# A 128-step oscillator scan on one core: the second stage's cubic by Horner's rule ahead of tanh's low part

## The chip, the cores and the metric

The kernel runs on one core of a Trainium2 chip. The metric is the device time in microseconds (us) of one execution; the median of several executions is compared.

## The reference

Three layers follow each other: a scan over 128 time steps of a FitzHugh-Nagumo network (8 sequences, 256 units), whose trace of q goes through a causal attention, then a small masked attention and a feed-forward layer. The scan takes most of the time, and the change is in it:

```python
def _derivative(q, p, drive, coupling, bias):
    i_couple = jnp.tanh(q) @ coupling.T
    dq = q - q ** 3 / 3.0 - p + drive + i_couple + bias
    dp = EPSILON * (q + ALPHA - BETA * p)
    return (dq, dp)

dq1, dp1 = _derivative(q, p, drive, coupling, bias)
dq2, dp2 = _derivative(q + 0.5 * DT * dq1, p + 0.5 * DT * dp1, drive, coupling, bias)
dq3, dp3 = _derivative(q + 0.5 * DT * dq2, p + 0.5 * DT * dp2, drive, coupling, bias)
dq4, dp4 = _derivative(q + DT * dq3, p + DT * dp3, drive, coupling, bias)
q_next = q + DT / 6.0 * (dq1 + 2 * dq2 + 2 * dq3 + dq4)
```

q and p are clipped after each step. Every stage needs the tanh of the stage before through a 256 x 256 product, so nothing of one step can run beside the next.

## The kernel before, in words

State is kept as 128 partitions by 16 columns (two halves of the 256 units by 8 sequences). A step is written as four stages, numbered 0 to 3 in the code (first to fourth here). In each, TensorE sums into one PSUM bank (state[0] to state[3]): products of the coupling matrix with a high and a low float16 part of tanh, and products with scaled identity matrices (`add`) that bring in the drive, p, q and the cube. The high part of tanh is that of a guess of the state (hi23 or hi41), so its products can run early; the low part th_lo (`low_tanh`, L794) is the true tanh, written by ScalarE to PSUM (`tanh`, L536), less the guess's. So a stage goes: ScalarE tanh, VectorE th_lo, TensorE `low_products`, a semaphore coupled[s], next tanh.

The cube goes the same way: cube_hi (`cube_high`, L797) is a float16 cube of the guess, and a low part comes from the true state. `cube_low` (L802) makes it with one tensor_tensor_scan over 16 columns of three elements each: out = factor * previous + addend, with factors 0, 1, q and addends q squared (`squared`, ScalarE, L540), a constant and -cube_hi (`less_cube`, ScalarE, L549). The third element of each group is the cube less cube_hi. For the second stage, factor1 is in SBUF and holds q2 as its third element; the other two stages' factors are in PSUM.

Order is that of the program on each engine, with semaphores between the engines; an instruction that waits holds all that stand behind it on its engine. VectorE opens the second stage with two subtractions of one difference: L847 writes q_act to PSUM for ScalarE, L848 writes q2 into factor1 and raises q2_ready. Then come q_lo, r2_q, th_lo, the scan, guess41, two sums of p and the cube_hi of guess41, whose square ScalarE makes (`guess_squared(1, ...)`, L592) ahead of the third stage's tanh (L595). In the third stage VectorE makes q_both = 2 q3 + q2, r3_q, a sum of p, p_guess and both_lo, and ScalarE less_cube(1) (L598) and both_hi (L600) ahead of the fourth stage's tanh (L603). TensorE's part of the second stage ends with the low products and then the cube's low part (L1159 to L1162).

GpSimd (L484 to L506) makes x_step and back each step (back waits for q2_ready), in eight of every 16 steps of seven chunks a part of the drive's conversion (two steps of each chunk its low part, `drive_low`, L464), and from step 34 the low part of a slice of the feed-forward weights (`weights_low`, L470). SP's queue issues the loads of those weights, each behind a wait on p_lo_ready.

Of the kernel before, what the change touches and what calls it, by code (L numbers as in the profile page):

```python
# [81 lines left out]
def fhn_attention_ffn(nc, x_feat, x_tok, cond_feat, cond_row, coupling_t, bias, wq_t, wk_t, wv_t,  # L82
                      wo, gamma, beta, wq2_t, wk2_t, wv2_e, wo2, w_gate_up_t, w_down_t, out):
    with ExitStack() as ctx:
        def sb(name, shape, dt=F32):
            return ctx.enter_context(nc.sbuf_tensor(name, shape, dt))

        def sem(name):
            return ctx.enter_context(nc.semaphore(name))
# [75 lines left out]

        factor1 = sb("factor1", [P, COLS, 3])
        factor2 = psum[:, 1, 0:3 * COLS].rearrange("p (n k) -> p n k", k=3)
        q2 = factor1[:, :, 2]
        factor3 = psum[:, 2, 0:3 * COLS].rearrange("p (n k) -> p n k", k=3)
# [117 lines left out]
        cube_hi_ready = [sem(f"cube_hi_ready{i}") for i in range(2)]  # L287
        cube_lo_ready = [sem(f"cube_lo_ready{i}") for i in range(3)]
        q_both_ready = sem("q_both_ready")
        both_hi_ready = sem("both_hi_ready")  # L290
        both_lo_ready = sem("both_lo_ready")
# [226 lines left out]
        def _(act):  # L518
# [20 lines left out]
            def squared(s, of):  # L539
                nc.scalar.activation((square[:, :], addend[:, 0, :, 0], addend[:, 0, :, 0], addend[:, 1, :, 0])[s], of,  # L540
                                     ACT.Square, scale=(by_cube0, by_cube, by_cube, by_cube3)[s]).then_inc(square_ready[s], 1)

            def guess_squared(i, of):
                nc.scalar.activation(guess_square[:, i, :], of, ACT.Square,  # L544
                                     scale=(by_cube, by_guess)[i]).then_inc(guess_square_ready, 1)

            def less_cube(i, now):
                act.wait_ge(cube_hi_ready[i], now)
                nc.scalar.activation(addend[:, i, :, 2], cube_hi[:, i, :], ACT.Copy, scale=-1.0)  # L549

            def short(s, of):
                nc.scalar.activation(q_16[:, s, :], of, ACT.Copy, scale=1.0 / SHORT_UNIT).then_inc(q_16_ready[s], 1)  # L552
# [6 lines left out]
            for now in range(1, T + 1):  # L559
# [20 lines left out]
                if now > 1:  # L580
                    act.wait_ge(clip_ready, now - 1)
                nc.scalar.activation(q_16[:, 0, :], q3, ACT.Copy,
                                     scale=1.0 / (3.0 * SHORT_UNIT)).then_inc(q_16_ready[0], 1)
                less_cube(0, now)

                act.wait_ge(act_ready, now)
                tanh(1, q_act)
                squared(1, q_act)
                act.wait_ge(r2_ready, now)
                short(1, r2_q[:, :])  # L590
                act.wait_ge(guess41_ready, now)
                guess_squared(1, guess41[:, :])  # L592

                act.wait_ge(coupled[1], now)
                tanh(2, state[1])  # L595
                squared(2, state[1])
                nc.scalar.activation(hi41[:, :], guess41[:, :], ACT.Tanh, scale=down_third).then_inc(hi41_ready, 1)
                less_cube(1, now)  # L598
                act.wait_ge(q_both_ready, now)
                nc.scalar.activation(both_hi[:, :], q_both[:, :], ACT.Copy, scale=1.0 / SHORT_UNIT).then_inc(both_hi_ready, 1)  # L600

# [136 lines left out]
        def _(dve):  # L738
            stt = nc.vector.scalar_tensor_tensor

            for factor in (factor1[:, :, :], factor2, factor3):
                nc.vector.memset(factor[:, :, 0], 0.0)
                nc.vector.memset(factor[:, :, 1], 1.0)
            for i in range(2):
                nc.vector.memset(addend[:, i, :, 1], -(1.0 + i) * HALF_H / SHORT_UNIT).then_inc(factors_set, 1)
# [26 lines left out]
            nc.vector.tensor_scalar(unit[:, :], unit_of[:, :], cscale[:, 1:2], None, ALU.mult).then_inc(unit_done, 1)  # L772
            nc.vector.tensor_scalar(down_by[:, :], down_of[:, :], cscale[0:1, 0:1], None, ALU.mult).then_inc(down_by_done, 1)
            dve.wait_ge(cond_in, 16)
            dve.wait_ge(unit_done, 1)
# [24 lines left out]
            def cube_low(s, factor, now):  # L800
                dve.wait_ge(square_ready[s], now)
                nc.vector.tensor_tensor_scan(cubes[:, s - 1, :, :].rearrange("p n k -> p (n k)"),  # L802
                                             factor.rearrange("p n k -> p (n k)"),
                                             addend[:, s // 3, :, :].rearrange("p n k -> p (n k)"), 0.0, ALU.mult,
                                             ALU.add).then_inc(cube_lo_ready[s - 1], 1)

            def low_p(now):
# [21 lines left out]
            for now in range(1, T + 1):  # L829
# [17 lines left out]
                nc.vector.tensor_tensor(q_act, state[0], poly[:, :], ALU.subtract).then_inc(act_ready, 1)  # L847
                nc.vector.tensor_tensor(q2, state[0], poly[:, :], ALU.subtract).then_inc(q2_ready, 1)  # L848
                dve.wait_ge(q_16_ready[0], now)
                axpy(q_lo[:, :], q3, 1.0 / (3.0 * SHORT_UNIT), q_16[:, 0, :], ALU.subtract).then_inc(q_lo_ready, 1)  # L850
                dve.wait_ge(q2_ready, now)
                axpy(r2_q[:, :], q3, -BACK / 3.0, q2).then_inc(r2_ready, 1)
                if now == 1:
# [4 lines left out]
                low_tanh(1, hi23, now)  # L858
                if now == 1:
                    dve.wait_ge(factors_set, 2)  # L860
                cube_low(1, factor1[:, :, :], now)
                axpy(guess41[:, :], q2, 6.0, q3, ALU.subtract).then_inc(guess41_ready, 1)
                axpy(p_sum1[:, :], q3, NEXT_Q[0] / 3.0, p_kept[:, :]).then_inc(booked[0], 1)
                dve.wait_ge(booked[0], 2 * now - 1)
                axpy(p_sum2[:, :], q2, NEXT_Q[1], p_sum1[:, :]).then_inc(booked[0], 1)
                dve.wait_ge(guess_square_ready, 2 * now)
                cube_high(1, guess41[:, :])

# [3 lines left out]
                dve.wait_ge(booked[0], 2 * now)  # L872
                axpy(r3_q[:, :], r2_q[:, :], -BACK, state[1]).then_inc(r3_ready, 1)
                axpy(p_sum3[:, :], state[1], NEXT_Q[2], p_sum2[:, :]).then_inc(booked[1], 1)
                if now < T:
                    dve.wait_ge(booked[1], now)
                    axpy(p_guess[:, :], guess41[:, :], NEXT_Q[3] / 3.0, p_sum3[:, :]).then_inc(p_guess_ready, 1)
                dve.wait_ge(both_hi_ready, now)
                axpy(both_lo[:, :], q_both[:, :], 1.0 / SHORT_UNIT, both_hi[:, :], ALU.subtract).then_inc(both_lo_ready, 1)

# [208 lines left out]
        def _(pe):  # L1089
# [14 lines left out]
            def add(s, which, moving, stop=False):  # L1104
                return mm(state[s], diag[:, which, :], moving, start=False, stop=stop)  # L1105
# [18 lines left out]
            def cube_low_of(i):  # L1124
                return cubes[:, i, :, 2]

            pe.wait_ge(hi41_ready, 1)
            for now in range(1, T + 1):
# [28 lines left out]
                add(1, PLUS, q_lo[:, :])  # L1157
                add(1, PLUS, q_16[:, 0, :])
                pe.wait_ge(lo_ready[1], now)  # L1159
                low_products(1, c_hi, th_lo[:, 1, :])  # L1160
                pe.wait_ge(cube_lo_ready[0], now)
                add(1, MINUS, cube_low_of(0), True).then_inc(coupled[1], 1)  # L1162

# [302 lines left out]
```

## Time and profile before

| | |
|---|---|
| median of 3 executions | 593.28 us (589.59 to 593.28) |
| the profiled execution | 590.03 us, its span 588.2 us |
| TensorE busy | 540.8 us (92%), 13399 matmuls |
| VectorE busy | 530.1 us (90%) |
| ScalarE busy | 421.5 us (72%) |
| GpSimd busy | 119.6 us (20%) |

Busy times of instructions that overlap on their engine are counted once, and an instruction's time can hold a wait for a neighbour; a busy share near 90% therefore doesn't say that an engine could take no more. The rows further below come from the same execution. In them L789 is the helper `axpy`, so the tiles tell which instruction it is; "factor" is factor1 and "q" q_16; names that differ only by a number share one name (p_sum, guess, r_q, th_lo).

### The profile page before, as it was taken

What the parts mean: (1) busy time and instruction counts of PE and PEld (TensorE: products, weight loads), DVE (VectorE), ACT (ScalarE), POOL (GpSimd) and SP (SyncE); (2) the same over time, 40 slices, a digit from 0 to 9 for tenths busy, and PEclk for the clock granted to TensorE, in tenths of its full rate; (3) what the DMA queues carried; (4) which work ended last, traced back from release to release, by engine and by line L of the source; (5) the groups of instructions that cost most, each with busy time, mean ns of one, the idle gap of its engine ahead of it and who ended that gap; (6) DMA issues with size and microseconds to landing.
All of it is one profiled execution on the core that took longest, in us unless ns stands there. A gap on an engine that the chain in (4) does not pass through costs nothing.

```text
span 588.2 us, 34452 instructions
## 1 busy us (share of the span) xinstructions
PE 540.8 (92%) x13399; PEld 488.5 (83%) x13399; DVE 530.1 (90%) x3825; ACT 421.5 (72%) x2782; POOL 119.6 (20%) x450
## 2 busy tenths in 40 slices
PE   3999999999999999999999999999999999998997
PEld 2888888888888888888888888888888886887897
DVE  7999999999999999999999999999999987756775
ACT  3777777777777777777777777777777774356553
POOL 8211121113212321232123212321111113000000
PEclk9999999999999999999999999999999999989999
DMA  5000000000000111100000000000000000000002
GB/s 169 22 22 22 22 22 23 22 22 22 23 22 22 41 40 40 40 4 4 4 4 6 4 3 5 4 4 4 6 4 4 4 4 1 0 1 2 1 1 71
DMA packets 6531, 10.95 MB, mean 19 GB/s; under 512 B 1744, under 2 KB 3040, under 8 KB 6368
## 3 DMA queue, kind: packets, MB, share of 16 engines
q1 hardware_dynamic: 6368, 8.76, 4.9%
q8 instruction: 105, 1.72, 1.2%
q14 instruction: 58, 0.48, 0.2%
HBM read 7.70 MB, written 1.05 MB: 15 GB/s over the span
## 4 chain that ended last, share of the span: by engine, by line
DVE 79%; PE 16%; issue 3%; ACT 1%; DMA 0%; DVEq 0%
DVE cubes L802 12%; DVE th_lo L794 10%; DVE p_sum L789 8%; DVE cube_hi L797 6%; DVE guess L789 5%; DVE r_q L789 5%; DVE p L813 4%; DVE psum L847 4%; DVE p_lo L789 4%; DVE p_guess L789 4%; DVE trace L813 3%; DVE poly L844 3%; DVE curve L834 2%; PE psum L1356 2%; PE psum L1358 2%
## 5 line engine op out<-in xcount | busy, mean ns | idle before, releaser
L1101 PE MATMUL psum<-hi,c_lo 128*128 128x8 f16 x2048 | 156.0, 171 | 2.5 <-DVE c_lo L784 2.5
L1101 PE MATMUL psum<-hi,c_hi 128*128 128x8 f16 x2048 | 155.8, 171 | 0.0
L1101 PE MATMUL psum<-th_lo,c_hi 128*128 128x8 f16 x2048 | 133.6, 173 | 0.5 <-issue 0.4
L1101 PEld LDWEIGHTS psum<-hi,c_lo 128*128 128x128 f16 x2048 | 125.7, 106 | 2.6 <-DVE c_lo L784 2.6
L1105 PE MATMUL psum<-resid,km 128*128 128x16 f16 x1024 | 109.0, 183 | 20.2 <-DVE p_lo L789 2.1
L1105 PE MATMUL psum<-q,km 128*128 128x16 f16 x768 | 111.5, 190 | 12.4 <-DVE q_lo L789 0.5
L1101 PEld LDWEIGHTS psum<-hi,c_hi 128*128 128x128 f16 x2048 | 121.6, 104 | 0.0
L536 ACT ACTIVATE psum<-psum 128x16 f32<-128x16 f32 x512 | 85.9, 168 | 48.1 <-PE psum L1105 35.1
L1105 PE MATMUL psum<-p_hi,km 128*128 128x16 f16 x896 | 113.2, 182 | 0.0
L1105 PE MATMUL psum<-p_lo,km 128*128 128x16 f16 x896 | 113.1, 182 | 0.0
L1101 PEld LDWEIGHTS psum<-th_lo,c_hi 128*128 128x128 f16 x2048 | 94.8, 106 | 12.9 <-issue 0.4
L496 POOL TENSOR_TENSOR back<-x_step,factor 128x16 f32<-128x16 f32 x127 | 28.6, 225 | 358.3 <-DVE factor L848 358.2
L1105 PE MATMUL psum<-cubes,km 128*128 128x16 f16 x512 | 98.6, 193 | 0.1
L1105 PEld LDWEIGHTS psum<-resid,km 128*128 128x128 f16 x1024 | 67.2, 106 | 30.8 <-DVE p_lo L789 27.0
L1105 PE MATMUL psum<-cube_hi,km 128*128 128x16 f16 x512 | 92.6, 181 | 0.0
L794 DVE TENSOR_TENSOR th_lo<-psum,hi 128x16 f16<-128x16 f32 x512 | 88.4, 173 | 0.4 <-ACT psum L536 0.4
L1105 PEld LDWEIGHTS psum<-q,km 128*128 128x128 f16 x768 | 67.4, 105 | 25.4 <-ACT q L552 23.4
L544 ACT ACTIVATE guess_square<-guess 128x16 f32<-128x16 f32 x255 | 55.2, 217 | 29.5 <-DVE guess L789 26.2
L1105 PEld LDWEIGHTS psum<-p_hi,km 128*128 128x128 f16 x896 | 74.0, 104 | 0.0
L540 ACT ACTIVATE addend<-psum 128x16 f32<-128x16 f32 x384 | 74.0, 193 | 0.0
L1105 PEld LDWEIGHTS psum<-p_lo,km 128*128 128x128 f16 x896 | 73.8, 104 | 0.0
L802 DVE TENSOR_TENSOR_SCAN cubes<-psum,addend 128x48 f16<-128x48 f32 x256 | 65.2, 254 | 0.0
(210 smaller groups left out, 1728.7 us busy)
## 6 DMA issues: line engine op xcount, KB each, us to landing
w_ffn<-in_w_gate_up_t SPq DMA_DIRECT2D x8, 256.0 KB, 2.7
w_ffn<-in_w_down_t SPq DMA_DIRECT2D x4, 256.0 KB, 2.9
xt<-in_x_tok SPq DMA_DIRECT2D x4, 256.0 KB, 3.0
hm<-in_cond_row SPq DMA_DIRECT2D x4, 256.0 KB, 4.1
out_y<-xt SPq DMA_DIRECT2D x8, 128.0 KB, 1.7
qtok<-in_x_feat SPq DMA_DIRECT2D x1, 896.0 KB, 4.9
ct<-in_coupling_t SPq DMA_DIRECT2D x1, 256.0 KB, 2.8
wqt<-in_wq_t SPq DMA_DIRECT2D x1, 256.0 KB, 5.1
```

What stands on the lines that cost most here:

```text
L496: nc.gpsimd.tensor_tensor(back[:, :], x_step[:, :], q2, ALU.subtract).then_inc(back_ready, 1)
L536: nc.scalar.activation(th, of, ACT.Tanh, scale=(down_third, down, down, down_twice)[s]).then_inc(tanh_ready[s], 1)
L540: nc.scalar.activation((square[:, :], addend[:, 0, :, 0], addend[:, 0, :, 0], addend[:, 1, :, 0])[s], of, ACT.Square, scale=(by_cube0, by_ ...
L544: nc.scalar.activation(guess_square[:, i, :], of, ACT.Square, scale=(by_cube, by_guess)[i]).then_inc(guess_square_ready, 1)
L789: return stt(out=dst, in0=a, scalar=scalar, in1=b, op0=ALU.mult, op1=op1)
L794: nc.vector.tensor_tensor(th_lo[:, s % 2, :], th, hi[:, :], ALU.subtract).then_inc(lo_ready[s], 1)
L797: stt(out=cube_hi[:, i, :], in0=guess_square[:, i, :], scalar=HALF_H / SHORT_UNIT / (1, 3)[i], in1=of, op0=ALU.subtract, op1=ALU.mult).the ...
L802: nc.vector.tensor_tensor_scan(cubes[:, s - 1, :, :].rearrange("p n k -> p (n k)"), factor.rearrange("p n k -> p (n k)"), addend[:, s // 3 ...
L813: return stt(out=dst, in0=raw, scalar=unit[:, low:low + 1], in1=high[:, :], op0=ALU.max, op1=ALU.min)
L847: nc.vector.tensor_tensor(q_act, state[0], poly[:, :], ALU.subtract).then_inc(act_ready, 1)
L1101: return mm(state[s][:, m * B:(m + 1) * B], part[:, k, m * P:(m + 1) * P], moving[:, k * B:(k + 1) * B], start=start, stop=stop)
L1105: return mm(state[s], diag[:, which, :], moving, start=False, stop=stop)
```

## The change

The second stage's cubic is written by Horner's rule. The subtraction of L848 writes q2 three times (48 columns, factor1 now four elements to a column: 0, q2, q2, q2); the addends (horner) are a scale, zero and a constant for the first three elements and -cube_hi for the fourth, copied by a new ScalarE instruction (less_cube_first). The scan has 64 elements for 48, no longer needs q2's square, which ScalarE no longer makes, and stands ahead of th_lo on VectorE. r2_q moves behind th_lo. On TensorE the cube's low part is added ahead of the low products, which now raise coupled[1].

Three more things move. ScalarE makes both_hi in the second stage, from 3 q2. guess41's square moves behind the third stage's tanh and square. Its cube_hi on VectorE moves from ahead of the third stage's th_lo to behind r3_q; both_lo now stands ahead of p_guess. At the start, one memset and one scaling (horner's first element) are added on VectorE.

```diff
@@ -163,9 +163,11 @@
         poly = sb("poly", [P, COLS])
 
 
-        factor1 = sb("factor1", [P, COLS, 3])
+        factor1 = sb("factor1", [P, COLS, 4])
+        horner = sb("horner", [P, COLS, 4])
+        cubes1 = sb("cubes1", [P, COLS, 4], F16)
         factor2 = psum[:, 1, 0:3 * COLS].rearrange("p (n k) -> p n k", k=3)
-        q2 = factor1[:, :, 2]
+        q2 = factor1[:, :, 3]
         factor3 = psum[:, 2, 0:3 * COLS].rearrange("p (n k) -> p n k", k=3)
         addend = sb("addend", [P, 2, COLS, 3])
         cubes = sb("cubes", [P, 3, COLS, 3], F16)
@@ -286,8 +288,8 @@
         guess_square_ready = sem("guess_square_ready")
         cube_hi_ready = [sem(f"cube_hi_ready{i}") for i in range(2)]
         cube_lo_ready = [sem(f"cube_lo_ready{i}") for i in range(3)]
+        less_cube_ready = sem("less_cube_ready")
         q_both_ready = sem("q_both_ready")
-        both_hi_ready = sem("both_hi_ready")
         both_lo_ready = sem("both_lo_ready")
         p_guess_ready = sem("p_guess_ready")
         p_next_ready = sem("p_next_ready")
@@ -548,6 +550,10 @@
                 act.wait_ge(cube_hi_ready[i], now)
                 nc.scalar.activation(addend[:, i, :, 2], cube_hi[:, i, :], ACT.Copy, scale=-1.0)
 
+            def less_cube_first(now):
+                act.wait_ge(cube_hi_ready[0], now)
+                nc.scalar.activation(horner[:, :, 3], cube_hi[:, 0, :], ACT.Copy, scale=-1.0).then_inc(less_cube_ready, 1)
+
             def short(s, of):
                 nc.scalar.activation(q_16[:, s, :], of, ACT.Copy, scale=1.0 / SHORT_UNIT).then_inc(q_16_ready[s], 1)
 
@@ -581,23 +587,23 @@
                     act.wait_ge(clip_ready, now - 1)
                 nc.scalar.activation(q_16[:, 0, :], q3, ACT.Copy,
                                      scale=1.0 / (3.0 * SHORT_UNIT)).then_inc(q_16_ready[0], 1)
-                less_cube(0, now)
+                less_cube_first(now)
 
                 act.wait_ge(act_ready, now)
                 tanh(1, q_act)
-                squared(1, q_act)
+                less_cube(0, now)
+                act.wait_ge(q2_ready, now)
+                nc.scalar.activation(both_hi[:, :], q2, ACT.Copy, scale=3.0 / SHORT_UNIT)
                 act.wait_ge(r2_ready, now)
                 short(1, r2_q[:, :])
-                act.wait_ge(guess41_ready, now)
-                guess_squared(1, guess41[:, :])
 
                 act.wait_ge(coupled[1], now)
                 tanh(2, state[1])
                 squared(2, state[1])
+                act.wait_ge(guess41_ready, now)
+                guess_squared(1, guess41[:, :])
                 nc.scalar.activation(hi41[:, :], guess41[:, :], ACT.Tanh, scale=down_third).then_inc(hi41_ready, 1)
                 less_cube(1, now)
-                act.wait_ge(q_both_ready, now)
-                nc.scalar.activation(both_hi[:, :], q_both[:, :], ACT.Copy, scale=1.0 / SHORT_UNIT).then_inc(both_hi_ready, 1)
 
                 act.wait_ge(coupled[2], now)
                 tanh(3, state[2])
@@ -738,9 +744,12 @@
         def _(dve):
             stt = nc.vector.scalar_tensor_tensor
 
-            for factor in (factor1[:, :, :], factor2, factor3):
+            for factor in (factor2, factor3):
                 nc.vector.memset(factor[:, :, 0], 0.0)
                 nc.vector.memset(factor[:, :, 1], 1.0)
+            nc.vector.memset(factor1[:, :, 0], 0.0)
+            nc.vector.memset(horner[:, :, 1], 0.0)
+            nc.vector.memset(horner[:, :, 2], -HALF_H / SHORT_UNIT)
             for i in range(2):
                 nc.vector.memset(addend[:, i, :, 1], -(1.0 + i) * HALF_H / SHORT_UNIT).then_inc(factors_set, 1)
             dve.wait_ge(consts, 1)
@@ -771,6 +780,8 @@
             dve.wait_ge(unit_of_done, len(BOUNDS) + len(DOWN_OF))
             nc.vector.tensor_scalar(unit[:, :], unit_of[:, :], cscale[:, 1:2], None, ALU.mult).then_inc(unit_done, 1)
             nc.vector.tensor_scalar(down_by[:, :], down_of[:, :], cscale[0:1, 0:1], None, ALU.mult).then_inc(down_by_done, 1)
+            nc.vector.tensor_scalar(horner[:, :, 0], cscale[:, 0:1].to_broadcast([P, COLS]), cscale[:, 0:1],
+                                    SIXTH_H / SHORT_UNIT * (0.5 / STATE_UNIT) ** 2, ALU.mult, ALU.mult).then_inc(factors_set, 1)
             dve.wait_ge(cond_in, 16)
             dve.wait_ge(unit_done, 1)
             nc.vector.tensor_scalar(q0[:, :], cf[:, :], unit[:, ONE:ONE + 1], None, ALU.mult).then_inc(q0_ready, 1)
@@ -803,6 +814,14 @@
                                              factor.rearrange("p n k -> p (n k)"),
                                              addend[:, s // 3, :, :].rearrange("p n k -> p (n k)"), 0.0, ALU.mult,
                                              ALU.add).then_inc(cube_lo_ready[s - 1], 1)
+
+            def cube_low_first(now):
+                dve.wait_ge(less_cube_ready, now)
+                dve.wait_ge(q2_ready, now)
+                nc.vector.tensor_tensor_scan(cubes1[:, :, :].rearrange("p n k -> p (n k)"),
+                                             factor1[:, :, :].rearrange("p n k -> p (n k)"),
+                                             horner[:, :, :].rearrange("p n k -> p (n k)"), 0.0, ALU.mult,
+                                             ALU.add).then_inc(cube_lo_ready[0], 1)
 
             def low_p(now):
                 dve.wait_ge(p_ready, now)
@@ -845,38 +864,38 @@
                 dve.wait_ge(poly_ready, now)
                 dve.wait_ge(coupled[0], now)
                 nc.vector.tensor_tensor(q_act, state[0], poly[:, :], ALU.subtract).then_inc(act_ready, 1)
-                nc.vector.tensor_tensor(q2, state[0], poly[:, :], ALU.subtract).then_inc(q2_ready, 1)
+                nc.vector.tensor_tensor(factor1[:, :, 1:4], state[0][:, :, None].to_broadcast([P, COLS, 3]),
+                                        poly[:, :, None].to_broadcast([P, COLS, 3]), ALU.subtract).then_inc(q2_ready, 1)
                 dve.wait_ge(q_16_ready[0], now)
                 axpy(q_lo[:, :], q3, 1.0 / (3.0 * SHORT_UNIT), q_16[:, 0, :], ALU.subtract).then_inc(q_lo_ready, 1)
-                dve.wait_ge(q2_ready, now)
-                axpy(r2_q[:, :], q3, -BACK / 3.0, q2).then_inc(r2_ready, 1)
+                if now == 1:
+                    dve.wait_ge(factors_set, 3)
+                cube_low_first(now)
                 if now == 1:
                     nc.vector.tensor_scalar(c2_lo, c_lo[:, :, :], 2.0, None, ALU.mult).then_inc(c_twice, 1)
                     for high, which in ((q_high, HIGH), (p_high, P_HIGH)):
                         nc.vector.tensor_copy(high[:, :], unit[:, which:which + 1].to_broadcast([P, COLS]))
 
                 low_tanh(1, hi23, now)
-                if now == 1:
-                    dve.wait_ge(factors_set, 2)
-                cube_low(1, factor1[:, :, :], now)
+                axpy(r2_q[:, :], q3, -BACK / 3.0, q2).then_inc(r2_ready, 1)
                 axpy(guess41[:, :], q2, 6.0, q3, ALU.subtract).then_inc(guess41_ready, 1)
                 axpy(p_sum1[:, :], q3, NEXT_Q[0] / 3.0, p_kept[:, :]).then_inc(booked[0], 1)
                 dve.wait_ge(booked[0], 2 * now - 1)
                 axpy(p_sum2[:, :], q2, NEXT_Q[1], p_sum1[:, :]).then_inc(booked[0], 1)
-                dve.wait_ge(guess_square_ready, 2 * now)
-                cube_high(1, guess41[:, :])
 
                 low_tanh(2, hi23, now)
                 cube_low(2, factor2, now)
                 axpy(q_both[:, :], state[1], 2.0, q2).then_inc(q_both_ready, 1)
                 dve.wait_ge(booked[0], 2 * now)
                 axpy(r3_q[:, :], r2_q[:, :], -BACK, state[1]).then_inc(r3_ready, 1)
+                dve.wait_ge(guess_square_ready, 2 * now)
+                cube_high(1, guess41[:, :])
                 axpy(p_sum3[:, :], state[1], NEXT_Q[2], p_sum2[:, :]).then_inc(booked[1], 1)
+                dve.wait_ge(q_both_ready, now)
+                axpy(both_lo[:, :], q_both[:, :], 1.0 / SHORT_UNIT, both_hi[:, :], ALU.subtract).then_inc(both_lo_ready, 1)
                 if now < T:
                     dve.wait_ge(booked[1], now)
                     axpy(p_guess[:, :], guess41[:, :], NEXT_Q[3] / 3.0, p_sum3[:, :]).then_inc(p_guess_ready, 1)
-                dve.wait_ge(both_hi_ready, now)
-                axpy(both_lo[:, :], q_both[:, :], 1.0 / SHORT_UNIT, both_hi[:, :], ALU.subtract).then_inc(both_lo_ready, 1)
 
                 low_tanh(3, hi41, now)
                 cube_low(3, factor3, now)
@@ -1122,7 +1141,7 @@
                 return last
 
             def cube_low_of(i):
-                return cubes[:, i, :, 2]
+                return cubes[:, i, :, 2] if i else cubes1[:, :, 3]
 
             pe.wait_ge(hi41_ready, 1)
             for now in range(1, T + 1):
@@ -1156,10 +1175,10 @@
                 add(1, Q_ONCE, q_16[:, 0, :])
                 add(1, PLUS, q_lo[:, :])
                 add(1, PLUS, q_16[:, 0, :])
+                pe.wait_ge(cube_lo_ready[0], now)
+                add(1, MINUS, cube_low_of(0))
                 pe.wait_ge(lo_ready[1], now)
-                low_products(1, c_hi, th_lo[:, 1, :])
-                pe.wait_ge(cube_lo_ready[0], now)
-                add(1, MINUS, cube_low_of(0), True).then_inc(coupled[1], 1)
+                low_products(1, c_hi, th_lo[:, 1, :], True).then_inc(coupled[1], 1)
 
                 high_products(2, hi23)
                 slope(2, now)
```

## Rows read from the trace of the kernel before

**Rows 1.** The page's chain of the work that ended last: shares of the span by engine.

```profile
DVE 79%; PE 16%; issue 3%; ACT 1%; DMA 0%; DVEq 0%
```

**Rows 2.** Line 847 alone: count, duration ns min/median/max, first and last start.

```profile
L847 DVE TENSOR_TENSOR psum<-psum,poly x128: 182/182/183, 10.9 to 478.2; 128x16 f32<-128x16 f32 x128
```

**Rows 3.** Timeline of VectorE, one step: start us, us, engine, line, operation, out<-in.

```profile
176.25 0.18 DVE L847 TENSOR_TENSOR psum<-psum,poly 128x16 f32<-128x16 f32 x1
176.34 0.17 DVE L848 TENSOR_TENSOR factor<-psum,poly 128x16 f32<-128x16 f32 x1
...
176.55 0.18 DVE L789 SCALAR_TENSOR_TENSOR r_q<-trace,factor 128x16 f32<-128x16 f32 x1
176.67 0.17 DVE L794 TENSOR_TENSOR th_lo<-psum,hi 128x16 f16<-128x16 f32 x1
176.77 0.26 DVE L802 TENSOR_TENSOR_SCAN cubes<-factor,addend 128x48 f16<-128x48 f32 x1
176.94 0.24 DVE L789 SCALAR_TENSOR_TENSOR guess<-factor,trace 128x16 f32<-128x16 f32 x1
...
177.47 0.18 DVE L797 SCALAR_TENSOR_TENSOR cube_hi<-guess_square,guess 128x16 f16<-128x16 f32 x1
177.56 0.17 DVE L794 TENSOR_TENSOR th_lo<-psum,hi 128x16 f16<-128x16 f32 x1
177.66 0.26 DVE L802 TENSOR_TENSOR_SCAN cubes<-psum,addend 128x48 f16<-128x48 f32 x1
177.83 0.15 DVE L789 SCALAR_TENSOR_TENSOR q_both<-psum,factor 128x16 f32<-128x16 f32 x1
177.89 0.16 DVE L789 SCALAR_TENSOR_TENSOR r_q<-r_q,psum 128x16 f32<-128x16 f32 x1
177.97 0.17 DVE L789 SCALAR_TENSOR_TENSOR p_sum<-psum,p_sum 128x16 f32<-128x16 f32 x1
...
179.91 0.18 DVE L847 TENSOR_TENSOR psum<-psum,poly 128x16 f32<-128x16 f32 x1
```

**Rows 4.** Timeline of ScalarE, the same step (in brackets: idle before, and releaser).

```profile
177.22 0.22 ACT L544 ACTIVATE guess_square<-guess 128x16 f32<-128x16 f32 x1 [0.24 <-DVE guess L789]
177.35 0.17 ACT L536 ACTIVATE psum<-psum 128x16 f32<-128x16 f32 x1
...
177.68 0.23 ACT L549 ACTIVATE addend<-cube_hi 128x16 f32<-128x16 f16 x1
...
178.22 0.17 ACT L536 ACTIVATE psum<-psum 128x16 f32<-128x16 f32 x1
...
178.36 0.22 ACT L552 ACTIVATE q<-r_q 128x16 f16<-128x16 f32 x1
178.47 0.21 ACT L555 ACTIVATE p_hi<-p_guess 128x16 f16<-128x16 f32 x1
```

**Rows 5.** Timeline of TensorE's matmuls, the same step.

```profile
176.90 0.28 PE L1101 MATMUL psum<-th_lo,c_hi 128*128 128x8 f16 x4
177.08 0.21 PE L1105 MATMUL psum<-cubes,km 128*128 128x16 f16 x1
...
177.97 0.21 PE L1105 MATMUL psum<-cubes,km 128*128 128x16 f16 x1
```

**Rows 6.** Timeline of GpSimd, the same step.

```profile
176.66 0.22 POOL L496 TENSOR_TENSOR back<-x_step,factor 128x16 f32<-128x16 f32 x1 [2.95 <-DVE factor L848]
176.84 0.32 POOL L473 TENSOR_TENSOR w_lo<-w_ffn,w_hi 128x64 fp32r<-128x64 f32 x1
```

**Rows 7.** Groups by line and shape, VectorE, 0 to 14 us: busy us, mean ns.

```profile
L789 DVE SCALAR_TENSOR_TENSOR resid<-xn,resid 128x128 f16<-128x128 f32 x1 | 0.3, 293 | 0.0
```

**Rows 8.** Timeline of VectorE, a step with the drive's low part on GpSimd.

```profile
209.20 0.18 DVE L847 TENSOR_TENSOR psum<-psum,poly 128x16 f32<-128x16 f32 x1
...
209.89 0.35 DVE L789 SCALAR_TENSOR_TENSOR guess<-factor,trace 128x16 f32<-128x16 f32 x1
```

**Rows 9.** Timeline of ScalarE, that step.

```profile
210.40 0.17 ACT L536 ACTIVATE psum<-psum 128x16 f32<-128x16 f32 x1
```

## The prediction

> **What bounds the kernel now.** I read the chain of waits first, and it names VectorE for 79% of the span [rows 1]. That share must not be taken as "VectorE has too much to do". The 128 steps of the scan take most of the time: the instruction of line 847 opens the second stage of every step, first at 10.9 and last at 478.2 us, so 127 steps take 467.3 us, 3.68 us each [rows 2]. Within one step I read the timelines of the engines side by side, for the step that opens at S = 176.25 and ends at 179.91 (3.66 us) [rows 3 to 6]. The reader is to see four rounds of the same relay: ScalarE's tanh, VectorE's low part th_lo, TensorE's products, then the next tanh. All times below are us after S.
>
> Second stage, now: tanh2 (the tanh that opens the third stage) is at 1.10, and two things release it. TensorE adds the cube's low part at 0.83, because the scan L802 runs from 0.52 to 0.78, behind th_lo at 0.42; it ends at 1.04 [rows 3, 5]. A matmul's end comes 0.04 ahead of its tanh: the third stage's last one ends at 178.18, and tanh3 follows at 178.22 [rows 4, 5]. So tanh2 could be at 1.08. It is at 1.10 because the guess's square at 0.97 is ahead of it on ScalarE, and the next instruction there comes 0.13 later [rows 4]. Third stage, now: th_lo at 1.31 (0.20 behind tanh2, a little held by cube_hi ahead of it at 1.22), its scan at 1.41, TensorE's last add at 1.72, tanh3 at 1.97, which is 0.87 behind tanh2 [rows 3 to 5].
>
> GpSimd is idle most of the step, but it touches VectorE. The guess at 0.69 takes 0.24 and ends at 177.18, 0.02 behind the weights' subtraction on GpSimd, which ran from 176.84 to 177.16 [rows 3, 6]. Its neighbours q_both and r_q take 0.15 and 0.16 [rows 3]. An operation with two SBUF inputs that starts behind such a GpSimd operation is held until that one is done.
>
> **The wide subtraction and the longer scan.** The subtraction of line 848 now writes 48 columns for 16. VectorE takes 0.293 for 128 columns [rows 7] and 0.17 for 16 [rows 3], 1.1 ns a column; so 32 more cost 0.034 and it runs from 0.09 to 0.295. The bounds are nothing and the 0.08 by which a 48-column scan holds VectorE longer than a 16-column subtraction (0.17 against 0.09) [rows 3]; I take 0.034 as it is the same kind of work. The scan needs q2; r_q, which waits for q2 today, starts 0.04 behind its end [rows 3], so the scan starts at 0.33. Its 48 columns take 0.26, 0.085 above 16 columns of a plain operation [rows 3]; taking off the 16 columns at 1.1 ns gives 2.1 ns a column, so 64 columns take 0.29 and hold VectorE 0.17 + 0.033 = 0.205. Its other wait, the copy of -cube_hi, is work that already stood in this place on ScalarE in the step before and is done well ahead.
>
> So th_lo of this stage starts at 0.535 in place of 0.42. This is the price of putting the cubic ahead. TensorE's low products follow 0.23 later, as now (0.42 to 0.65), at 0.765; the four take 0.28 [rows 3, 5] and now come last, to 1.045; tanh2 at 1.085. The cube's add waits for the scan's end at 0.62 and is hidden ahead of them, while TensorE waits for th_lo. What the scan had cost behind th_lo it now costs ahead of it: 0.015 won against 1.10, no more.
>
> **ScalarE in the second stage.** The square of q2 goes, and the copy of -cube_hi is made twice: one for one. The high part of q2 + 2 q3 is now 3 q2, an instruction moved from the third stage into a gap (q2 is ready at 0.33; tanh2 at 1.085). Its cost is nothing, and it would show only if ScalarE were late there. The short of r2 waits for r_q, which now stands behind th_lo, at 0.63 to 0.80; the short is at about 0.84 and clears tanh2 by more than 0.13. Its reader on TensorE stands behind some 15 small matmuls of the third stage.
>
> **The cube_hi of the guess, moved.** This is where I expect the loss. Ahead of th_lo it cost some hundredths. Now it stands behind th_lo, the scan, q_both and r_q of the third stage. From tanh2 = T: th_lo T + 0.20, scan 0.10 later, q_both 0.17, r_q 0.065, and the next issue 0.08 [rows 3]: cube_hi at T + 0.615, done at T + 0.785. ScalarE's copy less_cube(1) waits for it, and behind that copy in the same queue stands tanh3. A copy starts 0.035 after cube_hi's end (177.65 to 177.68) [rows 3, 4], at T + 0.82. The next instruction comes 0.11 later by the pair at 178.36 and 178.47, or 0.13 by the square and tanh2 [rows 4]; I take 0.115, near the pair that begins with a plain copy. So tanh3 is at T + 0.935 at the earliest, while TensorE would release it at T + 0.20 + 0.10 + 0.26 + 0.05 + 0.21 + 0.04 = T + 0.86 [rows 3 to 5]. The guess's square itself, behind tanh2 now, is done by T + 0.37 and holds nobody. tanh3 then stands at 1.085 + 0.935 = 2.02 against 1.97: 0.05 lost a step. Behind tanh3, the short of r3, p's high part and the last low part keep their distances: p_guess ends near T + 1.08, before its reader.
>
> **GpSimd.** It is released by the same wide subtraction, 0.034 later, and its result is read at the step's end. No transfer is moved: the loads wait on p_lo alone. Open is who is held when VectorE is first: the new scan is already running (from 0.33) when GpSimd's first operation is due (0.41 today, 0.44 then), and the rows show only the other order, the guess behind GpSimd's subtraction [rows 3, 6]. The Trainium skill, SBUF — State Buffer, section "Who interferes with whom", says that a VectorE instruction with two SBUF inputs and a GpSimd instruction that reads SBUF exclude each other, and that the order of issue decides which one blocks. By that rule the scan holds GpSimd back and the sum below stands; if all of GpSimd's work only shifts by 0.034, the first rival's sum holds. The trace agrees with the half that rows 3 and 6 show, VectorE blocked.
>
> **The sum.** 127 steps by 0.05 are 6.4 us. In the 14 steps in which GpSimd splits the drive's low part (two for each of seven chunks), the guess takes 0.35 and tanh2 comes at 1.20 (209.20 to 210.40) [rows 8, 9]; the square is out of its way then, which gives back 14 by 0.1, 1.4 us. The start gains a memset and a small scaling, under 0.3 by the widest row there [rows 7]; I take 0.1. Together +5.1 us. The profiled execution took 590.03 (588.2 span and 1.83 around it), so 595.1 on its scale. It lies 3.25 below the median of the three runs shown (593.28; the lowest is 589.59); I take some way between the two scales and forecast 596.5.
>
> **Rivals.** *r_q is caught by GpSimd.* The weights' subtraction starts at 0.59 today [rows 6], so at 0.62, and r_q at 0.63. If it counts as second, it ends at 0.96, the short goes to 1.00 and tanh2 to 1.115; in steps with the drive's low part (0.43 long) to 1.21 or more. That is 0.03 in 80 steps, 2.4 us, and the 1.4 us not given back: 599 on the profile's scale, 602 on the other. For it speaks the guess in rows 3; against it, that the new scan runs before GpSimd starts and may hold its first operation back, and the weights with it; then r_q is first and the guess, off the path now, is caught.
>
> *Faster after all.* If cube_hi is done in time for less_cube(1) to clear tanh3, TensorE sets tanh3 again: 1.085 + 0.86 = 1.945, 0.025 ahead of today. 127 of these are 3.2 us, with the 1.4 us 585.4 on the profile's scale (0.8% faster). It decides from the point at which less_cube(1) starts before T + 0.745, so cube_hi 0.075 earlier than I place it. For it: VectorE's distances behind th_lo are taken from one step. Against it: they repeat in all four stages.
>
> *No net change.* The wide subtraction and the scan's columns could be nearly free (bound: 0.067 less), which takes tanh2 to 1.02 and cancels the loss: 590, or 593 by the median. Against it speaks the rate of both kinds of work in the rows.
>
> **Numbers.** My forecast has a chance of 0.55, alone 592.5 to 600; r_q caught 0.22; faster after all 0.13; no net change 0.10. A change under 1% is about what a measurement of this kernel can't tell from none. Of my forecast (0.9%, near that bound) 0.33 falls within 1% and 0.22 above it; r_q caught gives 0.20 slower and 0.02 within; the faster case 0.06 faster and 0.07 within; no net change 0.09 within and 0.01 slower. That is 0.06 faster, 0.51 within, 0.43 slower. The range for 8 in 10 is 588 to 604: it takes in the caught r_q and the no-change case, and leaves out most of the faster one.
>
> **What will show it.** Right: line 847 to tanh2 near 1.085, th_lo near 0.535 behind a scan of 0.29; tanh2 to tanh3 0.92 to 0.95 with less_cube(1) ending its wait on cube_hi just ahead of tanh3; a step of 3.70. Wrong: a low product before 0.70; tanh3 following TensorE's last matmul by 0.04; r_q of 0.3 us, which is the first rival.

## The result, and the profile after

The changed kernel takes 607.82 us (605.72 to 610.32) against 591.65 for the one before: 2.8% slower, ratio 1.0277 with an interval of 1.0219 to 1.0335. The forecast, 596.5 and most likely within 1%, had the sign of its own sum right and the size wrong by a factor of three: the profiled execution took 605.72 against 590.03, 15.7 more, where the sum had 5.1.

All of it is in the 128 steps of the scan. The line that opens the second stage is 866 now; its row, with count, durations and first and last start, answers to [rows 2]:

```profile
L866 DVE TENSOR_TENSOR psum<-psum,poly x128: 182/182/183, 11.0 to 494.1; 128x16 f32<-128x16 f32 x128
```

127 steps take 483.1 us, 3.804 each against 3.680: 0.124 a step, 15.8 us. The chain of waits still names VectorE first, but for 69% against 79% [rows 1], and ScalarE is in it now:

```profile
DVE 69%; PE 17%; ACT 8%; issue 5%; DMA 0%; DVEq 0%
```

One step that answers to [rows 3], VectorE's timeline, from S = 182.50 to 186.28 (3.78 us):

```profile
182.50 0.18 DVE L866 TENSOR_TENSOR psum<-psum,poly 128x16 f32<-128x16 f32 x1
182.59 0.20 DVE L867 TENSOR_TENSOR factor<-psum,poly 128x48 f32<-128x48 f32 x1
182.71 0.17 DVE L800 SCALAR_TENSOR_TENSOR q_lo<-trace,q 128x16 f16<-128x16 f32 x1
182.90 0.29 DVE L821 TENSOR_TENSOR_SCAN cubes<-factor,horner 128x64 f16<-128x64 f32 x1
183.10 0.15 DVE L805 TENSOR_TENSOR th_lo<-psum,hi 128x16 f16<-128x16 f32 x1
183.17 0.18 DVE L800 SCALAR_TENSOR_TENSOR r_q<-trace,factor 128x16 f32<-128x16 f32 x1
183.26 0.30 DVE L800 SCALAR_TENSOR_TENSOR guess<-factor,trace 128x16 f32<-128x16 f32 x1
...
183.82 0.17 DVE L805 TENSOR_TENSOR th_lo<-psum,hi 128x16 f16<-128x16 f32 x1
183.93 0.26 DVE L813 TENSOR_TENSOR_SCAN cubes<-psum,addend 128x48 f16<-128x48 f32 x1
184.10 0.15 DVE L800 SCALAR_TENSOR_TENSOR q_both<-psum,factor 128x16 f32<-128x16 f32 x1
184.17 0.16 DVE L800 SCALAR_TENSOR_TENSOR r_q<-r_q,psum 128x16 f32<-128x16 f32 x1
184.25 0.17 DVE L808 SCALAR_TENSOR_TENSOR cube_hi<-guess_square,guess 128x16 f16<-128x16 f32 x1
...
186.28 0.18 DVE L866 TENSOR_TENSOR psum<-psum,poly 128x16 f32<-128x16 f32 x1
```

ScalarE's timeline of the same step, which answers to [rows 4]: L538 is the tanh, L555 the copy of -cube_hi that the long scan waits for, L558 the short of r2, L551 less_cube, L542 the square.

```profile
182.42 0.21 ACT L555 ACTIVATE horner<-cube_hi 128x16 f32<-128x16 f16 x1
...
183.38 0.21 ACT L558 ACTIVATE q<-r_q 128x16 f16<-128x16 f32 x1 [0.25 <-DVE r_q L800]
183.62 0.17 ACT L538 ACTIVATE psum<-psum 128x16 f32<-128x16 f32 x1
...
184.45 0.22 ACT L551 ACTIVATE addend<-cube_hi 128x16 f32<-128x16 f16 x1 [0.36 <-DVE cube_hi L808]
184.57 0.17 ACT L538 ACTIVATE psum<-psum 128x16 f32<-128x16 f32 x1
184.63 0.22 ACT L542 ACTIVATE addend<-psum 128x16 f32<-128x16 f32 x1
...
185.44 0.17 ACT L538 ACTIVATE psum<-psum 128x16 f32<-128x16 f32 x1 [0.27 <-PE psum L1124]
```

And TensorE's, which answers to [rows 5]:

```profile
183.25 0.21 PE L1124 MATMUL psum<-cubes,km 128*128 128x16 f16 x1
183.31 0.28 PE L1120 MATMUL psum<-th_lo,c_hi 128*128 128x8 f16 x4
...
184.24 0.21 PE L1124 MATMUL psum<-cubes,km 128*128 128x16 f16 x1
```

Read against the forecast, in us after S or between two events:

| | before | forecast | after |
|---|---|---|---|
| the second stage's scan starts | 0.52 | 0.33 | 0.40 |
| its th_lo starts | 0.42 | 0.535 | 0.60 |
| tanh2 | 1.10 | 1.085 | 1.12 |
| tanh2 to tanh3 | 0.87 | 0.935 | 0.95 |
| tanh3 to the next step | 1.69 | 1.69 | 1.71 |
| step | 3.66 | 3.71 | 3.78 |

The loss of the third stage is there as told: TensorE's last add ends at 184.45, yet tanh3 starts only at 184.57, 0.12 behind the start of the copy less_cube(1), which had waited 0.36 for cube_hi. In ScalarE's waits this row is new (us in total, times, longest):

```profile
ACT addend L551 <- DVE cube_hi L808: 47.0, 127, 0.5
```

The surprise is the scan: the copy is done at 182.63 and q2 at 182.79, and the scan starts at 182.90, not at 182.83. One more row, the instructions of line 820 in this step alone, tells what stands between. Line 820 is `dve.wait_ge(q2_ready, now)`, and it is an instruction of VectorE's queue:

```profile
L820 DVEq EVENT_SEMAPHORE  x1: 21/21/21, 182.8 to 182.8; - x1
```

### The profile page after: what moved, and what is told of

Its sections match the earlier page's. It is cut to its first block, busy times and chain, and to the rows that moved or that the text cites. A ratio compares the mean times of both kernels' runs of the same rounds, so it can differ in the third digit from the quotient of the medians.

```text
span 603.9 us, 34581 instructions
## 1 busy us (share of the span) xinstructions
PE 540.2 (89%) x13399; PEld 483.3 (80%) x13399; DVE 536.1 (89%) x3827; ACT 397.6 (66%) x2782; POOL 129.4 (21%) x450
## 3 DMA queue, kind: packets, MB, share of 16 engines
HBM read 7.70 MB, written 1.05 MB: 14 GB/s over the span
## 4 chain that ended last, share of the span: by engine, by line
DVE 69%; PE 17%; ACT 8%; issue 5%; DMA 0%; DVEq 0%
DVE th_lo L805 10%; DVE cubes L813 8%; DVE cubes L821 6%; DVE guess L800 5%; ACT addend L551 5%; DVE p_sum L800 4%; DVE p L832 4%; DVE psum L866 4%; DVE cube_hi L808 4%; DVE p_lo L800 4%; DVE r_q L800 3%; DVE trace L832 3%; DVE poly L863 3%; ACT psum L538 3%; DVE factor L867 2%
## 5 line engine op out<-in xcount | busy, mean ns | idle before, releaser
L538 ACT ACTIVATE psum<-psum 128x16 f32<-128x16 f32 x512 | 86.7, 169 | 55.1 <-PE psum L1124 39.1
L498 POOL TENSOR_TENSOR back<-x_step,factor 128x16 f32<-128x16 f32 x127 | 34.4, 271 | 364.3 <-DVE factor L867 364.2
L1124 PE MATMUL psum<-cubes,km 128*128 128x16 f16 x512 | 100.5, 196 | 7.2 <-DVE cubes L821 0.9
L805 DVE TENSOR_TENSOR th_lo<-psum,hi 128x16 f16<-128x16 f32 x512 | 85.9, 168 | 11.3 <-ACT psum L538 0.2
L551 ACT ACTIVATE addend<-cube_hi 128x16 f32<-128x16 f16 x256 | 56.1, 219 | 47.3 <-DVE cube_hi L808 47.3
L558 ACT ACTIVATE q<-r_q 128x16 f16<-128x16 f32 x256 | 55.2, 216 | 34.1 <-DVE r_q L800 34.1
L1124 PEld LDWEIGHTS psum<-cubes,km 128*128 128x128 f16 x512 | 53.3, 104 | 20.4 <-DVE cubes L821 20.2
```

Source lines behind the costliest of these rows:

```text
L498: nc.gpsimd.tensor_tensor(back[:, :], x_step[:, :], q2, ALU.subtract).then_inc(back_ready, 1)
L538: nc.scalar.activation(th, of, ACT.Tanh, scale=(down_third, down, down, down_twice)[s]).then_inc(tanh_ready[s], 1)
L805: nc.vector.tensor_tensor(th_lo[:, s % 2, :], th, hi[:, :], ALU.subtract).then_inc(lo_ready[s], 1)
```

## The experiments

My theory after the traces: the wait for q2 costs 0.065 because it is the second of two ahead of one operation; less_cube(1) ahead of tanh3 costs 0.08; ScalarE, crowded behind it, some 0.015 in the fourth stage. The first four kernels ran on one chip with 591.89 for the kernel before, the last three on another with 591.81.

**The order of the two waits.** The changed kernel with

```diff
-                dve.wait_ge(less_cube_ready, now)
                 dve.wait_ge(q2_ready, now)
+                dve.wait_ge(less_cube_ready, now)
                 nc.vector.tensor_tensor_scan(cubes1[:, :, :].rearrange("p n k -> p (n k)"),
```

> The changed kernel with one edit: ahead of the long scan VectorE waits for q2 first and for the copy of -cube_hi second. Theory: of two waits, the second became an instruction of its own (a semaphore event at 0.33 us after line 866, with the scan only 0.064 behind it); if that one is the wait that is long satisfied, the scan starts at 0.33 in place of 0.39, th_lo at 0.535, tanh2 at 1.055 in place of 1.12, and a typical step takes 3.715 in place of 3.78: 8.2 us in 127 steps, 599.6 us. If it is GpSimd's first operation that the running scan holds back, that operation shrinks from 0.27 towards 0.23. Rival: the scan starts late because of what a scan needs itself (data just written, q_lo ahead of it); then nothing moves, 607.8.

598.77 us, ratio 1.0121 (1.0073 to 1.0169): 9 us back. VectorE's timeline of a step from 179.38:

```profile
179.38 0.18 DVE L866 TENSOR_TENSOR psum<-psum,poly 128x16 f32<-128x16 f32 x1
179.47 0.20 DVE L867 TENSOR_TENSOR factor<-psum,poly 128x48 f32<-128x48 f32 x1
179.58 0.17 DVE L800 SCALAR_TENSOR_TENSOR q_lo<-trace,q 128x16 f16<-128x16 f32 x1
179.70 0.29 DVE L821 TENSOR_TENSOR_SCAN cubes<-factor,horner 128x64 f16<-128x64 f32 x1
179.91 0.15 DVE L805 TENSOR_TENSOR th_lo<-psum,hi 128x16 f16<-128x16 f32 x1
```

The scan is at 0.32 and th_lo at 0.53, where the forecast had put them. Line 820, now the wait for the copy, is still the one that is an instruction of its own; it passes at 179.5, while the subtraction runs. The rival, a cost of the scan itself, falls: the same scan with the same data started earlier. What is left is 0.03 from q2's end to the scan, no more than r_q took behind q2 with its one wait [rows 3]; the wait that is satisfied early shows no cost.

**cube_hi two places up.** The changed kernel with

```diff
                 low_tanh(2, hi23, now)
                 cube_low(2, factor2, now)
+                dve.wait_ge(guess_square_ready, 2 * now)
+                cube_high(1, guess41[:, :])
                 axpy(q_both[:, :], state[1], 2.0, q2).then_inc(q_both_ready, 1)
...
                 axpy(r3_q[:, :], r2_q[:, :], -BACK, state[1]).then_inc(r3_ready, 1)
-                dve.wait_ge(guess_square_ready, 2 * now)
-                cube_high(1, guess41[:, :])
```

> The changed kernel with one edit: the cube_hi of guess41 stands right behind the third stage's scan, two places up, ahead of q_both and r3_q. Theory: less_cube(1), which waits for it, holds tanh3; with cube_hi 0.15 earlier the copy clears ScalarE ahead of tanh3, tanh2 to tanh3 goes from 0.95 to 0.865, and the fourth stage's square is no longer crowded (tanh3 to the next tanh 0.863 to 0.847). Step 3.685 in place of 3.78, 12 us, 595.6. Rival: TensorE's run of matmuls sets tanh3, or r3_q, now later, takes the copy's place; then 0.93 or more between the two tanhs and at most 3 us.

594.14 us, ratio 1.0030 (1.0000 to 1.0059): 13.7 back. ScalarE's timeline:

```profile
178.89 0.17 ACT L538 ACTIVATE psum<-psum 128x16 f32<-128x16 f32 x1
...
179.55 0.22 ACT L551 ACTIVATE addend<-cube_hi 128x16 f32<-128x16 f16 x1 [0.19 <-DVE cube_hi L808]
179.75 0.17 ACT L538 ACTIVATE psum<-psum 128x16 f32<-128x16 f32 x1
179.83 0.19 ACT L542 ACTIVATE addend<-psum 128x16 f32<-128x16 f32 x1
...
180.59 0.17 ACT L538 ACTIVATE psum<-psum 128x16 f32<-128x16 f32 x1 [0.22 <-PE psum L1124]
```

The copy now clears 0.20 ahead of tanh3; tanh2 to tanh3 is 0.86. The square behind tanh3 takes 0.19 where it took 0.22, and tanh3 to the next tanh is 0.84 where it was 0.87: that is the crowding, and it goes with its cause. So the place of one 0.17 us instruction was worth 12 to 14 us, more than the order of the two waits.

**Both.** The two edits together.

> Both edits, the order of the two waits and the place of cube_hi. Theory: they are in different stages and add up: a step of 3.62, 587.5 us, about 0.7% under the kernel before. Rival: the gain of the second stage runs into TensorE's matmuls of the third, which then start th_lo's products late; 592 or more.

586.49 us, ratio 0.9893 (0.9831 to 0.9955): 1.1% faster than the kernel before, 21 us under the changed kernel. The single gains, 9.1 and 13.7, nearly add up, to more than the 16 that the change had lost, so the rest of the change gains. 127 steps take 3.630 each:

```profile
L866 DVE TENSOR_TENSOR psum<-psum,poly x128: 182/182/183, 11.0 to 472.0; 128x16 f32<-128x16 f32 x128
```

**The moves alone.** The kernel before, its cubic untouched, with the change's other moves: ScalarE's both_hi from 3 q2, `guess_squared(1, ...)` behind `squared(2, ...)`, both_lo ahead of p_guess, and on VectorE

```diff
-                dve.wait_ge(guess_square_ready, 2 * now)
-                cube_high(1, guess41[:, :])
                 low_tanh(2, hi23, now)
...
                 axpy(r3_q[:, :], r2_q[:, :], -BACK, state[1]).then_inc(r3_ready, 1)
+                dve.wait_ge(guess_square_ready, 2 * now)
+                cube_high(1, guess41[:, :])
```

> The kernel before with only the moves of the change: both_hi from 3 q2 in the second stage, guess41's square behind the third stage's tanh, its cube_hi behind r3_q, both_lo ahead of p_guess; the cubic as before. Theory: tanh2 loses the square ahead of it (1.075), tanh2 to tanh3 goes to 0.95 and tanh3 to the next tanh to 0.863, a step of 3.735; weighed over the kinds of steps +8.8 us, 600.4. Rival: the whole loss lies in the cubic and the moves are free or gain: 590 to 592.

601.56 us, ratio 1.0169 (1.0121 to 1.0217). The moves cost about 10 us without any new cubic; the wait of the copy for cube_hi is nearly that of the changed kernel (45.2 us in total against 47.0):

```profile
ACT addend L548 <- DVE cube_hi L796: 45.2, 127, 0.4
```

**The two waits in the kernel before.** Line 847 has two waits as well, for poly, VectorE's own product, and then for coupled[0]. The second, line 846, is an instruction of its own there too; in the step of [rows 3] it starts at 176.15, while poly (176.04 to 176.22) still runs:

```profile
L846 DVEq EVENT_SEMAPHORE  x128: 21/21/21, 10.9 to 478.2; - x128
176.04 0.17 DVE L844 TENSOR_TENSOR poly<-curve,trace 128x16 f32<-128x16 f32 x1
```

So poly is satisfied last, and by the first of the two waits. The kernel before with

```diff
-                dve.wait_ge(poly_ready, now)
                 dve.wait_ge(coupled[0], now)
+                dve.wait_ge(poly_ready, now)
                 nc.vector.tensor_tensor(q_act, state[0], poly[:, :], ALU.subtract).then_inc(act_ready, 1)
```

> The kernel before with one edit: ahead of line 847 VectorE waits for coupled[0] first and for poly, its own result, second. Theory: the second of two waits becomes an instruction of its own, and when it is the one that is satisfied last, the operation behind it starts 0.064 later; poly is the later of the two there, so every step gets 0.065 longer: 3.72 typically, 8.2 us, 600. Rival: what the changed kernel's scan lost is the scan's own, and the order of two waits is worth nothing: 592.

599.76 us, ratio 1.0163 (1.0107 to 1.0219): 8 us slower for swapping two lines. 127 steps take 475.8 us, 3.746 each against 3.680:

```profile
L847 DVE TENSOR_TENSOR psum<-psum,poly x128: 182/183/183, 10.8 to 486.6; 128x16 f32<-128x16 f32 x128
```

and from the start of poly to that of line 847, 0.21 in the kernel before (176.04 to 176.25), it is 0.28:

```profile
179.06 0.17 DVE L844 TENSOR_TENSOR poly<-curve,trace 128x16 f32<-128x16 f32 x1
179.34 0.18 DVE L847 TENSOR_TENSOR psum<-psum,poly 128x16 f32<-128x16 f32 x1
```

**The cubic alone.** The changed kernel with the moves taken back: guess41's square ahead of the third stage's tanh, its cube_hi ahead of the third stage's th_lo, both_hi from q_both.

```diff
...
                 short(1, r2_q[:, :])
+                act.wait_ge(guess41_ready, now)
+                guess_squared(1, guess41[:, :])
 
                 act.wait_ge(coupled[1], now)
                 tanh(2, state[1])
                 squared(2, state[1])
-                act.wait_ge(guess41_ready, now)
-                guess_squared(1, guess41[:, :])
...
```

> The changed kernel without its moves: the cubic by Horner's rule ahead of th_lo, but guess41's square, its cube_hi and both_hi where they were before. Theory: the guess, behind the scan, th_lo and r2_q now, ends near 1.06 where GpSimd's weights hold it, its square starts at 1.09 and tanh2 waits for it until 1.215; tanh2 to tanh3 near 0.87. Steps with weights take 3.785, those without 3.68; in sum about 603. Rival: the square is no hindrance; tanh2 at 1.12, 3.68 in all steps, 595.

605.28 us, ratio 1.0230 (1.0190 to 1.0269), and its mean step is 3.79. The scan's two waits stand here as in the changed kernel, so their 0.07 is in it. The rest is in these rows of one step, from VectorE, TensorE and ScalarE; L539 is the tanh, the last row tanh2:

```profile
180.46 0.18 DVE L867 TENSOR_TENSOR psum<-psum,poly 128x16 f32<-128x16 f32 x1
...
181.21 0.30 DVE L801 SCALAR_TENSOR_TENSOR guess<-factor,trace 128x16 f32<-128x16 f32 x1
...
181.26 0.28 PE L1121 MATMUL psum<-th_lo,c_hi 128*128 128x8 f16 x4
...
181.55 0.22 ACT L547 ACTIVATE guess_square<-guess 128x16 f32<-128x16 f32 x1
181.67 0.17 ACT L539 ACTIVATE psum<-psum 128x16 f32<-128x16 f32 x1
```

TensorE is done at 181.54, but the guess, behind the longer scan and held to 0.30, ends at 181.51; its square follows, and tanh2 comes behind the square, at 1.21 where it was 1.12. So the cubic needs the square's move; with the scan's waits in order, no run tried it without. In the 16 steps in which GpSimd has neither drive nor weights to work on, tanh2 is at 1.12 (median) here too. Undoing the moves as a whole mends little, and the intervals overlap; of the moves only the place of cube_hi was wrong.

**The old cubic with cube_hi well placed.** The moves alone, but cube_hi right behind the third stage's scan, as in the second experiment.

```diff
                 cube_low(2, factor2, now)
+                dve.wait_ge(guess_square_ready, 2 * now)
+                cube_high(1, guess41[:, :])
                 axpy(q_both[:, :], state[1], 2.0, q2).then_inc(q_both_ready, 1)
...
                 axpy(r3_q[:, :], r2_q[:, :], -BACK, state[1]).then_inc(r3_ready, 1)
-                dve.wait_ge(guess_square_ready, 2 * now)
-                cube_high(1, guess41[:, :])
```

> The kernel before with the moves, but cube_hi of guess41 right behind the third stage's scan; the cubic as before. It tells what the cubic itself is worth beside the kernel with both edits (586.5). Theory: tanh2 at 1.075, tanh2 to tanh3 0.86, the rest as before, 3.63 a step, 588; the Horner form with its waits in order is then worth 0.025 a step, 3 us. Rival: the gain of that kernel is all due to the moves: 586 or less.

588.61 us, ratio 0.9938 (0.9910 to 0.9966). The moves, placed so, gain 0.6% by themselves. The kernel with both edits has 0.9893, but the intervals overlap: what Horner's rule adds, 0.017 a step by this row (3.647 against 3.630), is 2 us that the times alone don't settle. The two traces agree on its place: the median of tanh2 is 1.05 with it and 1.08 without, that of tanh2 to tanh3 is 0.86 in both, and that of the step 3.60 against 3.63.

```profile
L846 DVE TENSOR_TENSOR psum<-psum,poly x128: 182/182/183, 10.9 to 474.1; 128x16 f32<-128x16 f32 x128
```

## Why the prediction was wrong

- **The scan's start: the step that failed.** It said that r_q, which waits for q2, starts 0.04 behind its end, "so the scan starts at 0.33", and that the other wait is "work that … is done well ahead". The copy was done ahead, but having two waits was not free: the one for q2 became an instruction, and the scan came 0.065 later. The prediction had put this at nothing. The kernel before held the same instruction, line 846, but there it is satisfied first, so no cost showed. Swapping the order in either kernel moves its time by 8 to 9 us. Of the 0.065 only 0.035 showed in tanh2, by a second error that partly hid the first: from th_lo to tanh2 the forecast had 0.55, and it is 0.52 in the changed kernel and in the one with its waits swapped, where tanh2 is at 1.05; of these 0.03, 0.02 is th_lo itself, 0.15 for 0.17.
- **cube_hi behind r3_q: mechanism right, price a little low.** With T for tanh2, cube_hi came at T + 0.63 for T + 0.615, tanh3 at T + 0.95 for T + 0.935. It was 0.08 a step against 0.87 before. That tanh3 waits for less_cube(1) and not for TensorE is shown by the second experiment.
- **"Behind tanh3 … keep their distances": missed.** The square right behind tanh3 was crowded too, 0.02 a step in tanh3 to the next step.
- **The wide subtraction and the scan's length: right.** 0.20 for 48 columns, 0.29 for 64 elements, and 0.20 from the scan's start to th_lo.
- **The sum.** 0.035, 0.015 and 0.02 a step are 8.9 us on top of the forecast's 5.1. The other 1.7 of the 15.7 lie in the forecast's use of one kind of step for all, as the starts of lines 847 and 866 show when the steps are sorted by what GpSimd does in them. The 84 steps with weights and no low part of the drive grew by 0.124 each. The 29 ahead of the weights, again without a low part, grew by 0.153: in the 16 of these in which GpSimd has no drive to work on either, tanh2 stood at 1.08 (median), with no square to lose, and went to 1.12. The 14 with a low part grew by 0.066, where the forecast had them 0.05 shorter: tanh2 came back from 1.20 to 1.12, but tanh2 to tanh3 went from 0.87 to 0.99. No run separates these parts.
- **The rivals.** r_q was not caught: 0.18 at 183.17, while the guess behind it was (0.30). "Faster after all" and "no net change" fell in the changed kernel, yet the first named the right lever: cube_hi 0.15 earlier does give tanh3 back to TensorE. Its counter-argument, distances that "repeat in all four stages", holds for the three that have a scan. The range ended at 604, since I had priced no wait beyond its semaphore; 607.8 lies outside.

## What to carry to other kernels

When an operation waits for two semaphores, look in the trace for the one that has become an instruction of its own (on VectorE, here, the second written), and write the waits so that this is the one satisfied first; over 127 steps it was worth 8 to 9 us. When an instruction is moved to clear a path, follow who waits for it on another engine and what stands behind that one in its queue: the moved cube_hi freed VectorE and blocked the next tanh on ScalarE. Then try the nearest earlier place before giving up the move: with the old cubic, two places up turned a loss of 1.7% into a gain of 0.6%.

## What the runs showed of the hardware

A second wait costs VectorE 0.065 to 0.07 us when it is the late one (0.066 by the mean step of the kernel before with its waits swapped; in the rounded rows 0.40 against 0.32 for the scan's start, and 0.28 against 0.21 from poly to line 847), and nothing that shows when it is satisfied early. Only VectorE's waits were swapped here.

The port rule weighed ahead of the result has its other half in these rows. In the changed kernel GpSimd's first operation, started at 182.94 under the running scan, takes 0.28 and ends at 183.22, 0.03 behind the scan; with the waits in order, where the scan ends 0.07 earlier beside that operation's start, it takes 0.23 (means of 127: 0.271 and 0.230). First the changed kernel, with the weights behind it:

```profile
182.94 0.28 POOL L498 TENSOR_TENSOR back<-x_step,factor 128x16 f32<-128x16 f32 x1 [2.99 <-DVE factor L867]
183.17 0.36 POOL L475 TENSOR_TENSOR w_lo<-w_ffn,w_hi 128x64 fp32r<-128x64 f32 x1
```

then the one with the waits swapped:

```profile
179.81 0.23 POOL L498 TENSOR_TENSOR back<-x_step,factor 128x16 f32<-128x16 f32 x1 [2.98 <-DVE factor L867]
```

The Trainium skill, SBUF — State Buffer, section "Who interferes with whom", has it that issue order decides who blocks; here VectorE came first and GpSimd paid. The hold is not general, though. In 13 steps of the kernel before, the guess started under a GpSimd operation whose inputs are one tensor and two scalars per partition, took 0.15 and ended 0.25 ahead of it, as in these two rows:

```profile
250.73 0.47 POOL L447 TENSOR_SCALAR xn<-qtok,bias_d,unit 128x128 f32<-128x128 f32 x1
250.80 0.15 DVE L789 SCALAR_TENSOR_TENSOR guess<-factor,trace 128x16 f32<-128x16 f32 x1
```

16 more elements of a scan cost 0.03 (0.26 to 0.29), 32 more columns of a subtraction 0.03 (0.17 to 0.20). The Trainium skill, DVE: opcode table, instruction layouts, handler registers and perf-mode slots, section "Datapath and trigger behaviour", says that the built-in scan runs at half throughput; the trace agrees, about twice the time per element.
